# A cross-attention's output projection multiplied into V, and identity transposes on TensorE at stage borders

### Which function is being tuned?

```python
xn = _layer_norm(x, ln_scale, ln_bias)         # x already normalized once
q = xn @ Wq                                    # 256 -> 512
k, v = jnp.split(y @ Wkv, 2, axis=-1)          # y: 77 tokens of 256
sim = jnp.einsum('bhid,bhjd->bhij', q * scale, k)
attn = jax.nn.softmax(sim - sim.max(-1, keepdims=True), axis=-1)
out = jnp.einsum('bhij,bhjd->bhid', attn, v)   # 8 heads of 64
return out.transpose(0, 2, 1, 3).reshape(B, Ttxt, 512) @ Wo    # 512 -> 256
...
x = x + jnp.tanh(g_xattn[1]) * _L1_xattn_ref(...)
```

### Which lines change?

In stage C, U = V_h Wo_h is made for each head once per batch element, as a block of 5 x 128 rows (8 heads x 78 padded keys) by 256 columns. The probabilities of all heads, laid side by side, are transposed in five blocks of 128, and five matmuls per tile give the layer's output directly. P·V, the evacuation of its result in two parts and the split projection go. V is made transposed and copied into a padded block; K, V and the three rounds of U take turns in one PSUM bank. The stage has one step less. Apart from that, TensorE transposes the identity into scratch PSUM at five places: 6 and 8 times at the end of A, 12 times at the start of F, 8 and 8 times at the end of C.

```diff
+def keep_busy(pe, scratch, ident, n):
+    for _ in range(n):
+        pe.transpose(scratch, ident[:, :], ident[:, :])
...
@@ first_attention, tensor
                     pv(n - 1, odd)
+                if T == TILES + 2:
+                    keep_busy(pe, ps_t[:, 0, 0:P], ident, 6)
                 if not odd and 0 <= n - 2 < NP:
                     out_proj(n - 2)
...
+            keep_busy(pe, ps_t[:, 0, 0:P], ident, 8)
@@ cross_attention
+    GROUPS = ((0, 1, 2), (3, 4))
...
+        K_AT, V_AT, U_AT = {-7: 0}, {-6: 0}, {-2: (0, 0), -1: (0, 1), 0: (0, 2)}
+        for b in range(1, B):
+            K_AT[8 * b - 7], V_AT[8 * b - 6] = b, b
+            U_AT.update({8 * b - 5 + i: (b, i) for i in range(3)})
+        U_BLOCKS = ((0, 1), (2, 3), (4,))
-        STEPS = range(-12, TILES + 3)
+        STEPS = range(-12, TILES + 2)
...
+            def u_proj(b, r):
+                pe.wait_ge(v_made, b + 1)
+                if r:
+                    pe.wait_ge(u_out, len(U_BLOCKS) * b + r)
+                for i, k in enumerate(U_BLOCKS[r]):
+                    from_c = [c for c in (k - 1, k) if 0 <= c < C]
+                    for c in from_c:
+                        at = 2 * P * c + P * (k - c)
+                        mm = pe.matmul(ps_u[:, i * D:(i + 1) * D], vt[:, at:at + P], wo_raw[:, c, :],
+                                       start=c == from_c[0], stop=c == from_c[-1])
+                mm.then_inc(e_u, 1)
...
-                for j in range(4):
-                    mm = pe.transpose(ps_t[0:S, g % 2, j * TOK:(j + 1) * TOK], prob[:, T % 4, 4 * g + j, 0:S],
+                for j, k in enumerate(GROUPS[g]):
+                    mm = pe.transpose(ps_t[:, g, j * TOK:(j + 1) * TOK], prob_all[:, T % 4, k * P:(k + 1) * P],
                                       ident[:, :])
...
+            def out(T):
+                n, t = divmod(T, 2)
...
+                for k in range(KC):
+                    mm = pe.matmul(ps_y[:, t * D:(t + 1) * D], pt[:, n % 2, k, t * TOK:(t + 1) * TOK], u_blk[:, b % 2, k, :],
+                                   start=k == 0, stop=k == KC - 1)
                 mm.then_inc(e_y, 1)
...
-                if 0 <= n - 1 < NP:
-                    pv(n - 1, odd)
-                if not odd and 0 <= n - 2 < NP:
-                    out_proj(n - 2)
...
+                if T == TILES:
+                    keep_busy(pe, ps_s[:, 0, 0:P], ident, 8)
+                if 0 <= T - 1 < TILES:
+                    out(T - 1)
+                if T in K_AT:
+                    k_proj(K_AT[T])
+                if T in V_AT:
+                    v_proj(V_AT[T])
+                if T in U_AT:
+                    u_proj(*U_AT[T])
+            keep_busy(pe, ps_s[:, 0, 0:P], ident, 8)
...
@@ feed_forward, tensor
             x_transpose(head)
+            keep_busy(pe, ps_y[:, 0, 0:P], ident, 12)
```

More of the change, by code:

```diff
@@ L894, in cross_attention @@
     xd = x_dst.rearrange("(n t p) d -> n p t d", t=2, p=P)
-    assert PB == 4 and 4 * S <= 512 and G * 4 == H and HR * C * RG == H and HR * C == 4
+    KC = -(-H * S2 // P)
+    GROUPS = ((0, 1, 2), (3, 4))
+    NG = len(GROUPS)
+    TWO = HC * S2
+    assert PB == 4 and C * S <= 512 and SPLIT and HC == RG == 2 and HR == 1 and C == 4 and not bias and not setup
+    assert KC == C + 1 and P < TWO and (C - 1) * (TWO - P) + TWO <= 2 * P
     wq_raw, wk, cx, ln_sb, wv, wo_raw = early
@@ L916, in cross_attention @@
         q = sb("q", [P, 2, C, PAIR])
-        prob = sb("prob", [P, 4, H, S2])
+        prob_all = sb("prob", [P, 4, KC * P])
+        prob = prob_all[:, :, 0:H * S2].rearrange("p r (h s) -> p r h s", s=S2)
         half_sum = sb("half_sum", [P, 2, H, S2 // 2])
@@ L921, in cross_attention @@
         rsum = sb("rsum", [P, 2, H])
[L922 to L934, removed]
+        pt = sb("pt", [P, 2, KC, PAIR])
+        wq = [sb("wq_hi", [P, DC, HD], F32R), sb("wq_lo", [P, DC, HD], F32R)]
+        xt = [sb("xt_hi", [P, 2, DC, PAIR], F32R), sb("xt_lo", [P, 2, DC, PAIR], F32R)]
         ps_s = ctx.enter_context(nc.psum_tensor(f"{tag}_ps_s", [P, RG, 512], F32))
         ps_t = ctx.enter_context(nc.psum_tensor(f"{tag}_ps_t", [P, 2, 512], F32))
-        ps_o = ctx.enter_context(nc.psum_tensor(f"{tag}_ps_o", [P, C, PAIR], F32))
+        ps_y = ctx.enter_context(nc.psum_tensor(f"{tag}_ps_y", [P, 512], F32))
+        ps_u = ctx.enter_context(nc.psum_tensor(f"{tag}_ps_u", [P, 512], F32))
         ps_m = ctx.enter_context(nc.psum_tensor(f"{tag}_ps_m", [P, MB, 512], F32))
[L941 to L957, removed]
+        s_later = sem("later_in")
         s_ctx = [sem("ctx0"), sem("ctx1")]
@@ L1001, in _ @@
             for n in range(NP):
-                if n % PB == 0 and n and n // PB + 1 < B:
-                    b = n // PB + 1
+                if n % PB == 1 and n // PB + 2 < B:
+                    b = n // PB + 2
                     sp.wait_ge(e_v, b - 1)
@@ L1022, in k_proj @@
                     pe.wait_ge(s_ctx[b % 2], 16 * ((b + 1) // 2))
-                    pe.wait_ge(q_made, PB * b)
+                    pe.wait_ge(u_out, len(U_BLOCKS) * b)
                 for c in range(C):
                     for k in range(DC):
-                        mm = pe.matmul(k_place(b, c), wk[:, k, c * P:(c + 1) * P],
+                        mm = pe.matmul(ps_u[:, c * S:(c + 1) * S], wk[:, k, c * P:(c + 1) * P],
                                        cx[:, b % 2, k, :], start=k == 0, stop=k == DC - 1)
@@ L1030, in v_proj @@
             def v_proj(b):
[L1031 to L1035, removed]
-                mm.then_inc(e_v, 1)
+                pe.wait_ge(k_made, b + 1)
+                for c in range(C):
+                    for k in range(DC):
+                        mm = pe.matmul(ps_u[:, c * S:(c + 1) * S], wv[:, k, c * P:(c + 1) * P],
+                                       cx[:, b % 2, k, :], start=k == 0, stop=k == DC - 1)
+                mm.then_inc(e_v, 1)
+            def u_proj(b, r):
[9 more added lines that the diff above has]
+                mm.then_inc(e_u, 1)
             def x_transpose(n):
@@ L1040, in x_transpose @@
                     pe.wait_ge(ln, n - HEAD + 1)
[L1041 to L1047, removed]
+                if n:
                     pe.wait_ge(q_made, n)
@@ L1058, in q_proj @@
                 pe.wait_ge(x_out_of, n + 1)
-                if n >= 4:
-                    pe.wait_ge(d_fin, n - 3)
-                if n == 0 and SPLIT:
+                if n == 0:
                     pe.wait_ge(wq_hi, 1)
@@ L1065, in q_proj @@
                 for c in range(C):
-                    ops = [(k, w, a) for k in range(DC) for w, a in passes(wq, xt)]
+                    ops = [(k, w, a) for k in range(DC) for w, a in split_passes(wq, xt)]
                     for i, (k, w, a) in enumerate(ops):
@@ L1097, in p_transpose @@
                                       ident[:, :])
                 mm.then_inc(e_t, 1)
-            def pv(n, part):
+            def out(T):
+                n, t = divmod(T, 2)
                 b = n // PB
[L1103 to L1137, removed]
+                pe.wait_ge(t_out, NG * (T + 1))
@@ L1138, in out_proj @@
+                if T % (2 * PB) == 0:
+                    pe.wait_ge(u_out, len(U_BLOCKS) * (b + 1))
+                if n and t == 0:
+                    pe.wait_ge(d_fin, n)
+                for k in range(KC):
+                    mm = pe.matmul(ps_y[:, t * D:(t + 1) * D], pt[:, n % 2, k, t * TOK:(t + 1) * TOK], u_blk[:, b % 2, k, :],
+                                   start=k == 0, stop=k == KC - 1)
                 mm.then_inc(e_y, 1)
@@ L1143, in _ @@
                     for k in range(DC):
-                        mm = pe.matmul(ps_o[:, 0, c:c + 1], wq_raw[:, k, c * P:(c + 1) * P], ln_sb[:, 1, k:k + 1],
+                        mm = pe.matmul(ps_y[:, c:c + 1], wq_raw[:, k, c * P:(c + 1) * P], ln_sb[:, 1, k:k + 1],
                                        start=k == 0, stop=k == DC - 1)
@@ L1151, in _ @@
                 if 0 <= T < TILES:
-                    for g in range(G // 2):
-                        p_transpose(T, g)
+                    p_transpose(T, 0)
                 if 0 <= n + 2 < NP:
@@ L1159, in _ @@
                 if 0 <= T < TILES:
-                    for g in range(G // 2, G):
-                        p_transpose(T, g)
-                if 0 <= n - 1 < NP:
-                    pv(n - 1, odd)
-                if not odd and 0 <= n - 2 < NP:
-                    out_proj(n - 2)
-                if (T + 5) % 8 == 0 and 0 <= (T + 5) // 8 < B:
-                    k_proj((T + 5) // 8)
-                if (T + 3) % 8 == 0 and 1 <= (T + 3) // 8 < B:
-                    v_proj((T + 3) // 8)
-                if T == -2:
-                    v_proj(0)
+                    p_transpose(T, 1)
+                if T == TILES:
[9 more added lines that the diff above has]
+            keep_busy(pe, ps_s[:, 0, 0:P], ident, 8)
         @block.scalar
@@ L1209, in k_evacuate, with u_evacuate @@
```

(113 more changed lines are left out.)

62 lines of the change are left out of this document (9 added, 53 removed).

### What did one profiled run look like?

One profiled execution on the slowest core, in us unless ns is written; L12 is line 12 of the kernel. 1 busy time (PEld: TensorE's weight loads), 2 busy tenths in 40 slices (PEclk: granted clock), 3 DMA queues, 4 the chain that ended last, 5 costly groups with the idle time before them and its releaser, 6 DMA issues.

```text
span 1952.6 us, 60589 instructions
## 1 busy us (share of the span) xinstructions
PE 1837.3 (94%) x26589; PEld 1491.5 (76%) x26589; DVE 1191.2 (61%) x1658; ACT 1083.9 (56%) x1900; POOL 731.4 (37%) x1008
## 2 busy tenths in 40 slices
PE   6999799999999999998899988999999999999997
PEld 4666578888777878887778867788887877887875
DVE  7888533232424323242655537888988888888885
ACT  5666344343434434442545545777777667877763
POOL 6899500000100000000433322555656565656452
PEclk9999999999999999999899999999999999999999
DMA  5332100000000000021111115212332243124211
GB/s 160 103 112 69 50 1 22 1 22 1 22 16 8 22 1 22 1 66 40 41 41 34 35 39 136 74 57 62 107 95 62 63 116 84 55 65 112 73 56 32
DMA packets 147006, 106.24 MB, mean 54 GB/s; under 512 B 19993, under 2 KB 143153, under 8 KB 146737
## 3 DMA queue, kind: packets, MB, share of 16 engines
q1 hardware_dynamic: 146736, 102.28, 17.9%
HBM read 76.77 MB, written 25.49 MB: 52 GB/s over the span
## 4 chain that ended last, share of the span: by engine, by line
PE 39%; ACT 8%; DVE 3%; issue 3%; POOL 0%; DMA 0%; POOLq 0%; ACTq 0%; DVEq 0%
PE E_ps_o L2130 12%; PE E_ps_o L2075 5%; PE E_ps_s L2111 5%; PE E_ps_o L2092 3%; PE C_ps_m L1136 3%; PE C_ps_m L1068 2%; PE E_ps_o L2082 2%; ACT head L2318 2%; PE C_ps_s L1083 1%; ACT e_raw L2329 1%; ACT E_prob L2292 1%; ACT C_q L1202 1%; DVE E_negmax L2608 1%; PE C_ps_o L1113 1%; PE C_ps_t L1096 1%
## 5 line engine op out<-in xcount | busy, mean ns | idle before, releaser
L2292 ACT ACTIVATE E_prob<-E_ps_s,E_negmax 128x1024 f32<-128x1024 f32 x256 | 284.7, 1115 | 144.1 <-DVE E_negmax L2608 143.6
L2608 DVE TENSOR_REDUCE E_negmax<-E_ps_s 128x1 f32<-128x1024 f32 x256 | 301.5, 1219 | 82.2 <-PE E_ps_s L2111 81.8
L2615 DVE STREAM_TRANSPOSE E_prob<-E_prob 128x1024 f32<-128x1024 f32 x256 | 303.9, 1226 | 23.8 <-ACT E_prob L2292 11.4
L2130 PEld LDWEIGHTS E_ps_o<-E_prob,E_vrep 32*64 32x64 f32 x15872 | 231.1, 130 | 63.1 <-ACT head L2318 56.7
L2130 PE MATMUL E_ps_o<-E_prob,E_vrep 32*64 32x128 f32 x15872 | 262.3, 274 | 11.4 <-ACT head L2318 3.6
L1709 ACT ACTIVATE F_raw<-F_ps,ffn_scales 128x512 f32<-128x512 f32 x128 | 88.1, 688 | 288.3 <-PE F_ps L1611 288.3
L1611 PE MATMUL F_ps<-F_ha,ffn_w_rounded 128*128 128x512 f32 x1024 | 240.7, 395 | 0.0
L1611 PE MATMUL F_ps<-F_hb,ffn_w_rounded 128*128 128x512 f32 x1024 | 240.2, 395 | 0.0
L1611 PEld LDWEIGHTS F_ps<-F_ha,ffn_w_rounded 128*128 128x128 f32 x1024 | 190.9, 188 | 48.5 <-issue 1.7
L1611 PEld LDWEIGHTS F_ps<-F_hb,ffn_w_rounded 128*128 128x128 f32 x1024 | 192.0, 188 | 46.9
L2511 POOL TENSOR_TENSOR head<-head 128x512 f32<-128x512 f32 x93 | 119.0, 1280 | 250.4 <-ACT head L2318 250.4
(11 more groups left out here) (318 smaller groups left out, 3908.3 us busy)
## 6 DMA issues: line engine op xcount, KB each, us to landing
E_vrep<-E_v_all SPq DMA_DIRECT2D x128, 256.0 KB, 3.2
shared<-in_L_ffn_h_wT SPq DMA_DIRECT2D x16, 512.0 KB, 3.8
E_v_all<-E_vst SPq DMA_DIRECT2D x32, 256.0 KB, 2.2
C_x<-x SPq DMA_DIRECT2D x20, 256.0 KB, 4.4
F_x<-x SPq DMA_DIRECT2D x9, 512.0 KB, 3.7
A_x<-in_x SPq DMA_DIRECT2D x16, 256.0 KB, 4.9
x<-A_x SPq DMA_DIRECT2D x16, 256.0 KB, 2.2
x<-F_x SPq DMA_DIRECT2D x16, 256.0 KB, 2.1
```

The source lines that it names most:

```text
L2130: mm = pe.matmul(low[64 * j:64 * j + 64, g, :], vrep[rows, slot, KB // 4 * (quarter % 2) + k, dh * j:dh * (j + 1)], prob[rows, u % 2, :, j ...
L2292: act.activation(prob[:, s // UT % 2, s % UT, j, :], ps_s[:, j, :], ACT.Exp, bias=negmax[:, at:at + 1], scale=1.0, accum_out=den[:, 2 * c ...
L2608: dve.tensor_reduce(negmax[:, at:at + 1], ps_s[:, j, :], AX.X, ALU.max, negate=True).then_inc(d_max, 1)
L2615: dve.transpose(at, at).then_inc(d_t, 1)
```

### How fast was the old version?

| | before |
|---|---|
| median of 3 runs | 1957.47 us |
| profiled execution | 1954.31 us, span 1952.6 us |
| PE busy | 1837.3 us (94%) |
| PEld busy | 1491.5 us (76%) |
| DVE busy | 1191.2 us (61%) |
| ACT busy | 1083.9 us (56%) |
| POOL busy | 731.4 us (37%) |
| granted clock of TensorE, mean | 0.983 |

### Did it help?

The edit saved 1.3% of the run time.

The changed kernel takes 1931.7 us (median of four runs, 1927.98 to 1933.38) against 1955.85 us (1953.81 to 1959.98): a ratio of 0.9869, 95% interval 0.9851 to 0.9886, so 24 us less. The profiled execution took 1933.38 us against 1954.31 us.

The account below looks back on a forecast made before the run. TensorE was taken to bound the second cross-attention's steady part, single handovers its end. 1957.5 us minus 9 (steady part), 9 (tail) and 2 (turned identity) gave about 1938 us, range 1927 to 1948.

Parts of the forecast that it names:

- The work: Second cross-attention's steady part: 24 us less over 16 tile pairs, 15 us more for U, so about 9 us gained.
- TensorE's waits in the steady part: Second cross-attention's steady part: TensorE hardly waits, so matmul work taken away there is time; no gain from waits.
- The tail: Second cross-attention, last scores to landed store: 14 to 16 us instead of 31 us, 4 us of it waiting; 9 us saved.
- The turned identity: Identity transposes filling TensorE's waits at the feed-forward border and in the attention's tail, where granted clock was low: 2 us gained.
- The strongest way to slower: K, V and U rounds sharing one PSUM bank: five handovers per batch at 1.5 us, 30 us, giving 1967 us; slower 0.04.

### Why was the prediction right?

The kernel got 24 us faster where about 20 us were forecast, and the cause is the projection taken into V: with it alone, without a single identity transpose, the kernel took 1929.36 us, with the transposes alone 1957.83 us (ratio 1.0008 to the kernel before, interval 0.9992 to 1.0023), with both 1931.7 us. That the total fits so well is in part luck. From its first scores to its landed store the changed stage won 36 us, twice the 18 us forecast for it, in work and in waits alike; and 19 us were lost again at stage entries and in the last stage, where the forecast had no term.

- **The work.** Forecast: about 9 us less over the whole stage, as ten full-width passes and fewer transposes replace P·V and the split projection, and U costs 15 us again. Measured from the first scores to the landed store: TensorE's busy time fell from 219.5 to 202.4 us, 17.1 us. The price of a pass, borrowed from a 512-column matmul of the feed-forward at 0.235 us, was 0.216 us; over 384 passes that makes the change about 7 us cheaper than forecast (an estimate). Another part is clock: the tail ran at a mean granted clock of 0.82 before and of 1.00 after. With U left out for three of four batches, the stretch from first to last scores went from 189.4 to 179.2 us: 3.4 us for each U, 3.8 us forecast.

- **TensorE's waits in the steady part.** The forecast said that TensorE "hardly waits" there and gave nothing for it. Over the whole stretch from first to last scores TensorE stood idle for 12.4 us before and for 0.7 us after. These 11.7 us are the term that was missing. They are no matter of the ends alone: 3.2 us lay in the first 20 us, 1.4 us in the last 10 us and 7.8 us in between, mostly scores that waited for q and P·V that waited for the handover of its result in two parts.

- **The tail.** Forecast: 14 to 16 us from the last scores to the landed store. Measured: 15.0 us, 31.4 us before, and TensorE's idle time in it fell from 9.0 to 1.3 us, where 9 us less were forecast for waits and clock together. The length was right, and for the reason given: the handover in two parts and a step are gone, and two output products, one addition and the store are left after the softmax. The turned identity has no part in it: with the projection alone the tail took 14.2 us, also at clock 1.00, and TensorE stood idle for 2.2 us of them where 4 us of waiting were forecast.

- **The turned identity.** Forecast: 2 us. At the border into the feed-forward it did what it is for: the granted clock from 240 to 245 us is 1.00 where it was 0.50, that is 2.4 GHz where it was 1.2, and the feed-forward takes 2.9 us less. As a whole it brings nothing. Eight transposes between the last two output products cost 0.87 us on the chain. And the 76 instructions that the ones ahead of the second attention add to the program bring a second stop into that stage's entry: after the branch into it TensorE runs one transpose and stands for 3.4 us, until 1.3 us after the next block of instructions has landed. That the stage then begins at the very end of a block is inferred from this, and fits what moving it did. With 24 more instructions ahead of it the stop was gone, and the first scores came 24.3 us after the feed-forward's last matmul instead of 28.4 us. The Trainium skill, page Runtime: NRT & Kernel Launch, section Instruction fetch mechanics, says that a taken branch to a block that is not among the two at hand forces a fetch before execution goes on; the trace agrees, with a branch of 3.7 to 4.6 us on TensorE that ends 1.3 to 1.5 us after such a block has landed, in every kernel.

- **What was not seen at all: the last stage.** Its code is the same, but it took 746.4 and 743.7 us in two traces of the changed kernel, and 737.0 us before. Five more identity transposes in an idle place, which put its first instruction where it lay in a block before, brought it to 736.9 us; and the unchanged kernel, with its last stage shifted by the same 10 instructions, took 743.7 us there. So 7 to 9 us of the gain were lost to where the blocks of instructions begin, and not to the projection. The same section of the Trainium skill says that crossing a block is mostly hidden; the trace agrees for most blocks and not for all: of the 150 that were fetched in this stage TensorE visibly waited for 9 in the kernel before (7.5 us) and for 20 in the changed one (13.7 us).

- **V ahead of the first scores.** The change makes V of the first batch element before the q projection, at half clock. That costs 3.8 us at the stage's entry, which the forecast did not look at: with the second stop gone, the first scores came 24.3 us after the feed-forward's last matmul, and 20.5 us after it when V was also put behind the q projection.

- **The strongest way to slower** was that K, V and the rounds of U, which share one PSUM bank, hold TensorE for 30 us. They do not: between the first and the last scores TensorE is idle for 0.7 us in all, and with U left out for three batches the stretch shrank by the time of its passes and no more.

The cost of each place in a block is shown by moving code, and that the stops are waits for instructions by where they end. Why one place stalls more than another is not shown: no run changed the fetch itself. Open too are the 1.6 us at the entry of the last stage. Its first products took 5.96 us instead of 4.38 us, at a lower clock; they did so with the projection alone as well (5.98 us), and not in the two kernels without transposes between the last two output products but with 9 or 40 of them at the stage's end.

### What carries over to other kernels?

Multiplying a linear projection into V pays twice when each V serves many rows: by work, and by the evacuations and handovers between the two products. These weigh most in the last steps of a pipeline (9.0 us of TensorE's idle time in a tail of 31.5 us, 12.4 us in the 209 us ahead of it), but they add up in the steady part too: read a stage's waits over its whole length before calling it bound by one engine. When a change adds or removes instructions of a long straight program, compare the stages whose code did not change as well: if one of them moved by one per cent, shift it by a few instructions in an idle place before blaming the change. With the filler trimmed, V moved and both stages' places set, the kernel took 1916.07 us, a ratio of 0.9808 to the kernel before where the change as it was made has 0.9869.

### What was not expected of the hardware?

Instructions reach TensorE in packets of 16.4 KB, about 250 instructions each. Where they begin moved an untouched stage of 740 us between 736.9 and 746.4 us, reproducibly: 737.0, 736.9 and 738.3 us at the old place in three different programs, 746.4, 743.7 and 743.7 us ten instructions earlier, in three traces of two programs, 738.0 to 741.1 us at five others. TensorE's waits for which the profile names no releaser, 40 of 40 in three traces of this stage, ended 1.2 to 1.7 us after such a packet had landed. At the branch over the second copy of the feed-forward each kernel stood 6.3 to 7.1 us without work on TensorE, of which the branch itself took 3.7 to 4.6 us; six traces, whose stage seems to begin at a block's end, show 3.4 to 4.6 us more. In the changed kernel loads of x kept the DMA engines 97% busy meanwhile; whether they delay the fetch was not tried.

A chain of waits is not a picture of an engine's idle time: the softmax of the last tile lay on the chain for 5.9 us, and TensorE was free for 0.2 to 0.3 us of them.
